# Attention denominators: running totals on GpSimd and on DMA, four banks for maxima, and two steps weighed in one stretch

**Trace summary.** The page is one execution under the profiler, slowest core; times in us unless marked ns, Lnnn a source line. Parts: engine busy times, 40 slices in busy tenths (PEclk is TensorE's granted clock), DMA queues, the critical chain, the costliest instruction groups (busy, mean ns, idle before and its releaser), DMA issues. The chain is left out here.

```text
span 3549.0 us, 63639 instructions
## 1 busy us (share of the span) xinstructions
PE 3203.9 (90%) x19253; PEld 1267.4 (36%) x19254; DVE 2145.8 (60%) x4127; ACT 1682.7 (47%) x3230; POOL 1860.5 (52%) x698
## 2 busy tenths in 40 slices
PE   6998998999989999999999999999999999777391
PEld 3444444444433333333333333333333333133150
DVE  4433433443457777777677776777777777167246
ACT  4222222222205666566566665656656666545012
POOL 2010010100026878779788787878878878733304
PEclk9999999999979999999999999999999999899695
DMA  5032140230361511221121122123112111053356
GB/s 181 30 136 71 48 157 32 86 126 24 114 186 52 166 46 40 67 67 46 43 72 46 38 69 50 39 65 76 43 41 70 46 37 46 23 194 125 139 174 207
DMA packets 192753, 294.73 MB, mean 83 GB/s; under 512 B 37311, under 2 KB 105841, under 8 KB 190770
## 3 DMA queue, kind: packets, MB, share of 16 engines
q1 hardware_dynamic: 179858, 244.67, 23.5%
q0 software_dynamic: 12576, 45.95, 3.8%
HBM read 174.92 MB, written 114.84 MB: 82 GB/s over the span
## 5 line engine op out<-in xcount | busy, mean ns | idle before, releaser
L1094 ACT ACTIVATE prob<-ps_score 128x512 f32<-128x512 f32 (+4 forms) x2432 | 1195.1, 567 | 640.9 <-PE ps_score L1009 510.6
L1125 DVE TENSOR_REDUCE part_cross<-ps_max 128x1 f32<-128x400 f32 (+1 forms) x2048 | 1040.6, 567 | 305.9 <-PE ps_max L992 301.0
L938 POOL TENSOR_TENSOR prob_sum<-prob_sum,prob 128x2048 f32<-128x2048 f32 x224 | 1014.9, 4531 | 35.5 <-ACT prob L1094 18.7
L992 PE MATMUL ps_max<-ks,qs 96*128 96x400 f16 (+5 forms) x2816 | 952.8, 342 | 18.7 <-DMA qs<-qc_scratch 16.2
L1009 PE MATMUL ps_score<-qs,ks 97*128 97x512 f16 (+4 forms) x2432 | 859.4, 368 | 39.6 <-DMA qs<-max_row 15.5
L1028 PE MATMUL ps_y<-prob,vs 128*32 128x512 f32 (+4 forms) x4864 | 613.4, 577 | 7.8 <-ACT prob L1094 4.2
L938 POOL TENSOR_TENSOR prob_sum<-prob 128x2048 f32<-128x2048 f32 x112 | 508.3, 4539 | 164.6 <-ACT prob L1094 164.6
L992 PEld LDWEIGHTS ps_max<-ks,qs 96*128 96x128 f16 x2816 | 273.0, 97 | 784.6 <-DVE part_cross L1125 412.5
L1125 DVE TENSOR_REDUCE part_self<-ps_max 128x1 f32<-128x512 f32 (+3 forms) x768 | 395.3, 552 | 211.1 <-PE ps_max L995 109.4
L1009 PEld LDWEIGHTS ps_score<-qs,ks 97*128 97x128 f16 (+1 forms) x2432 | 239.0, 99 | 295.0 <-ACT prob L1094 98.7
L603 DVE SCALAR_TENSOR_TENSOR strips<-ps,b_heads,strips 128x512 f16<-128x512 f32 (+1 forms) x160 | 110.2, 703 | 198.0 <-ACT strips L509 197.7
(11 more groups left out here) (242 smaller groups left out, 4017.6 us busy)
## 6 DMA issues: line engine op xcount, KB each, us to landing
ks<-kc_scratch SPq DMA_DIRECT2D x51, 400.2 KB, 5.8
rec<-rec_scratch SPq DMA_DIRECT2D x256, 64.0 KB, 2.1
qs<-qc_scratch SPq DMA_DIRECT2D x102, 128.0 KB, 7.2
vs<-vc_scratch SPq DMA_DIRECT2D x17, 768.0 KB
kc_scratch<-strips SPq DMA_DIRECT2D x32, 400.2 KB, 3.3
vc_scratch<-v_out SPq DMA_DIRECT2D x48, 256.0 KB, 2.3
qs<-q_scratch SPq DMA_DIRECT2D x96, 128.0 KB, 5.1
ks<-k_scratch SPq DMA_DIRECT2D x48, 256.0 KB, 4.9
```

Source lines behind the costliest of these rows:

```text
L938: pool.tensor_tensor(total, so_far, prob[:, s % PROBS], ALU.add).then_inc(prob_added, 1)
L992: last = pe.matmul(bank[:, 0:n_k], qs[a][p][0:HL, c, h, t * P:(t + 1) * P], ks[a][p][0:HL, h, k0:k0 + n_k], start=True, stop=True)
L1094: act.activation(prob[0:k, s % PROBS, h, f:BANK], ps_score[0:k, n % RING, f:BANK], ACT.Exp, scale=SCALE / WEIGHT ** 2).then_inc(prob_ready, 1)
L1125: dve.tensor_reduce(part[a][:, u, i:i + 1], bank[:, 0:n_k], AX.X, ALU.max).then_inc(max_done, 1)
```

**Starting point.**

- median of 3 runs: 3545.65 us
- profiled execution: 3550.68 us, span 3549.0 us
- TensorE busy: 3203.9 us (90%), granted clock 0.952
- VectorE busy: 2145.8 us (60%)
- GpSimd busy: 1860.5 us (52%)
- ScalarE busy: 1682.7 us (47%)
- attention steps with GpSimd sums: 1083.7 to 3087.1 us

**Reference program.**

```python
q, k, v = heads(x @ Wq + bq), heads(x @ Wk + bk), heads(x @ Wv + bv)      # 4 x 16 heads x 1024 x 32
att = where(causal, q @ k.T * 32 ** -0.5, -inf)
y = softmax(att) @ v
qc, kc, vc = heads(x @ Wcq + bcq), heads(ctx @ Wck + bck), heads(ctx @ Wcv + bcv)   # 1601 keys
y = y + softmax(qc @ kc.T * 32 ** -0.5) @ vc
y = merge_heads(y) @ Wp + bp
x = layernorm(x + y)
```

**Patch.** The two `prob_sum` buffers and the eighth slot of `prob` give way to two running totals per kind of attention, one for GpSimd and one for DMA. The exponentials of the first one or two steps of a sum are written straight into the totals (letters `p` and `d` in `PLAN`). Every later step is added to a total, by a GpSimd instruction (`P`) or by an accumulating DMA of 1 MB that GpSimd issues (`D`). A group so has 24 GpSimd additions (6 of them over cut tiles, that is 21 full tiles' worth), 7 DMA additions, and 7 products with ones, all over totals. These products go to a bank of the score ring (`den_item`), and the bank that they had goes to the maxima, which have four. The weighings of an even step and of the odd one after it are issued one behind the other. What is late in a group is done in the first slots of the next (`due`), and a group has as many slots as steps. The scaling of the outputs moves from GpSimd to VectorE. The diff, cut to this:

```diff
-        RING = 3
+        RING, SCORES = 4, 3
         ps_max = ctx.enter_context(nc.psum_tensor("ps_max", [P, RING, BANK], F32))
-        ps_score = ctx.enter_context(nc.psum_tensor("ps_score", [P, RING, BANK], F32))
+        ps_score = ctx.enter_context(nc.psum_tensor("ps_score", [P, SCORES, BANK], F32))
         ps_y = ctx.enter_context(nc.psum_tensor("ps_y", [P, BANK], F32))
-        ps_den = ctx.enter_context(nc.psum_tensor("ps_den", [P, BANK], F32))
...
-        PROBS, ADD_SLOTS = 8, 2
+        PROBS = 7
         prob = sb("prob", [P, PROBS, HG, BANK], F32)
-        prob_sum = sb("prob_sum", [P, ADD_SLOTS, HG, BANK], F32)
+        pool_sum, dma_sum = ([sb(f"{n}{a}", [P, HG, BANK], F32) for a in range(2)] for n in ("pool_sum", "dma_sum"))
...
+        weigh_slot = [s + (1 if steps[s][2] % 2 or s in last_step else 2) for s in range(STEPS)]
+        PLAN = {(0, CROSS): "pdPPDPPDPPDPP", (0, SELF): "pPPP",
+                (1, CROSS): "pdPPDPPDPPDPP", (1, SELF): "pdPPDPPP"}
+        role = [PLAN[c, a][kt] for c, a, kt, *_ in steps]
+        sums = {"p": pool_sum, "P": pool_sum, "d": dma_sum, "D": dma_sum}
+        pool_adds = [s for s in range(STEPS) if role[s] == "P"]
+        dma_adds = [[s for s in range(STEPS) if role[s] == "D" and sum_of[s] % 2 == a] for a in range(2)]
+        in_ring = [s for s in range(STEPS) if role[s] not in "pd"]
+
+        def opening(s):
+
+            return max(i for i in range(s + 1) if role[i] == role[s].lower())
+
+        def home(s):
+
+            if role[s] in "pd":
+                return sums[role[s]][sum_of[s] % 2]
+            return prob[:, in_ring.index(s) % PROBS]
 
         terms = []
         for n in range(SUMS):
-            s = min(i for i in range(STEPS) if sum_of[i] == n)
-            while s <= last_step[n]:
-                of = [s]
-                while whole(s) and len(of) < TERM_STEPS and of[-1] < last_step[n] and whole(of[-1] + 1):
-                    of.append(of[-1] + 1)
-                slot = of[-1] + (ADD_DELAY if len(of) > 1 else 1)
+            of_sum = [s for s in range(STEPS) if sum_of[s] == n]
+            latest = min([i for i in range(STEPS) if sum_of[i] == n + 2] + [STEPS + i for i in range(STEPS) if sum_of[i] == n + 2 - SUMS]) - 1
+            found = [(weigh_slot[s], (s,)) for s in of_sum if role[s] == "N"]
+            for letters, delay in (("pP", 3), ("dD", 4)):
+                of = tuple(s for s in of_sum if role[s] in letters)
+                if of:
+                    found.append((min(latest, weigh_slot[of[-1]] + (delay if len(of) > 1 else 0)), of))
+            found = [(max(slot for slot, _ in found), of) for _, of in found]
...
+        copy_slot = [weigh_slot[last_step[n]] for n in range(SUMS)]
+        rec_slot = [den_slot[n] + 2 for n in range(SUMS)]
+        scale_slot = [den_slot[n] + 6 for n in range(SUMS)]
+        SLOTS = STEPS
+        LATE = max(scale_slot) + 1 - STEPS
...
-            def add(g, j):
-
-                i, s = adds[j]
-                q, first_step = added.index(i), terms[i][0][0]
+            def add(g, s):
+
+                c, a, kt, f, *_ = steps[s]
+                k, total = keys(a, kt), sums[role[s]][sum_of[s] % 2]
                 pool.wait_ge(prob_ready, g * PROB_COUNT + (s + 1) * HG)
-                total = prob_sum[:, q % ADD_SLOTS]
-                if s == first_step + 1:
-                    so_far = prob[:, first_step % PROBS]
-                    if not (isinstance(g, int) and g == 0 and q < ADD_SLOTS):
-                        m = user_before(q, len(added), ADD_SLOTS)
-                        pool.wait_ge(den_done, g * TERMS + (added[m] + 1 - (TERMS if m < 0 else 0)))
+                if role[s] == "P":
+                    j = pool_adds.index(s)
+                    pool.wait_ge(pv_done, g * STEPS + (opening(s) + 1))
+                    if not (isinstance(g, int) and g == 0 and j == 0):
+                        pool.wait_ge(pool_added, g * len(pool_adds) + j)
+                    pool.tensor_tensor(total[0:k, :, f:BANK], total[0:k, :, f:BANK], home(s)[0:k, :, f:BANK], ALU.add)\
+                        .then_inc(pool_added, 1)
                 else:
-                    so_far = total
-                    pool.wait_ge(prob_added, g * ADDS + j)
-                pool.tensor_tensor(total, so_far, prob[:, s % PROBS], ALU.add).then_inc(prob_added, 1)
-
-            def scale(g, n):
-
-                c, a = n // 2, n % 2
-                pool.wait_ge(rec_loaded[a], g * (16 * HG * QC) + 16 * HG * (c + 1))
-                pool.wait_ge(y_copied, g * SUMS + (n + 1))
-                pool.tensor_tensor(y_raw[a][:, :], y_raw[a][:, :], rec[a][:, :], ALU.mult).then_inc(y_scaled, 1)
-                if a == SELF:
-                    pool.wait_ge(y_scaled, g * SUMS + (n + 1))
-                    if not (isinstance(g, int) and g == 0):
-                        pool.wait_ge(y_stored[c], g * 16)
-                    pool.tensor_tensor(y_out[c][:, :], y_raw[CROSS][:, :], y_raw[SELF][:, :], ALU.add).then_inc(y_sum, 1)
-
-            def body(g, p, ahead):
-                for s in range(SLOTS + 1):
+                    j, adds = dma_adds[a].index(s), len(dma_adds[a])
+                    pool.wait_ge(pv_done, g * STEPS + (opening(s) + 1))
+                    if not (isinstance(g, int) and g == 0 and j == 0):
+                        pool.wait_ge(dma_added[a], g * (16 * adds) + 16 * j)
+                    pool.sem_inc(dma_begun, 1)
+                    pool.dma_start(total[0:k, :, f:BANK], home(s)[0:k, :, f:BANK], accum_op=ALU.add)\
+                        .then_inc(dma_added[a], 16)
...
+                if role[of[-1]] == "P":
+                    pe.wait_ge(pool_added, g * len(pool_adds) + (pool_adds.index(of[-1]) + 1))
+                elif role[of[-1]] == "D":
+                    pe.wait_ge(dma_added[a], g * (16 * len(dma_adds[a])) + 16 * (dma_adds[a].index(of[-1]) + 1))
                 else:
                     pe.wait_ge(prob_ready, g * PROB_COUNT + (of[0] + 1) * HG)
-                    term = prob[:, of[0] % PROBS]
-                if i == first_term[n] and not (isinstance(g, int) and g == 0 and n == 0):
-                    pe.wait_ge(den_copied, g * SUMS + n)
+                term = home(of[0])
+                if i == first_term[n] and not (isinstance(g, int) and g + den_slot[n] // STEPS == G):
+                    wait_bank(pe, g + den_slot[n] // STEPS, den_item(n))
...
-            def body(g, p, ahead):
+            def body(g, p, ahead, late=False):
                 some_jobs, done = jobs if ahead else last_jobs, 0
-                for s in range(SLOTS):
-
-                    pieces = [lambda h=h: scores(g, p, s, h) for h in range(HG) if s < STEPS]
-                    if 0 < s <= STEPS:
-                        pieces.insert(HG - 1, lambda: weigh(g, p, s - 1))
-                    pieces += [lambda i=i: add_term(g, i) for i in range(TERMS) if terms[i][1] == s]
-                    start, upto = done, min(jobs_until[s], len(some_jobs))
-                    for i, piece in enumerate(pieces, 1):
-                        piece()
-                        while done < min(upto, start + ((upto - start) * i + len(pieces) // 3) // len(pieces)):
-                            job(g, p, done, some_jobs[done])
-                            done += 1
-                    while done < upto:
-                        job(g, p, done, some_jobs[done])
-                        done += 1
+                for s in range(LATE if late else SLOTS):
+                    start, upto = done, 0 if late else min(jobs_until[s], len(some_jobs))
+
+                    def some(part, parts):
+                        nonlocal done
+                        until = min(upto, start + ((upto - start) * part + parts // 3) // parts)
+                        for n in range(done, until):
+                            job(g, p, n, some_jobs[n])
+                        done = max(done, until)
+
+                    if not late:
+                        scores(g, p, s, 0)
+                    some(1, 6)
+                    if not late:
+                        scores(g, p, s, 1)
+                    some(2, 6)
+                    if not late:
+                        scores(g, p, s, 2)
+                    some(3, 6)
+                    for step, group in due(weigh_slot, s, g, late):
+                        weigh(group, p if step < s else 1 - p, step)
+                    some(4, 6)
+                    if not late:
+                        scores(g, p, s, 3)
+                    some(5, 6)
+                    for i, group in due(term_slot, s, g, late):
+                        add_term(group, i)
+                    some(6, 6)
...
+            def scale(g, n):
+
+                c, a = n // 2, n % 2
+                dve.wait_ge(rec_loaded[a], g * (16 * HG * QC) + 16 * HG * (c + 1))
+                dve.wait_ge(y_copied, g * SUMS + (n + 1))
```

(105 more changed lines are left out.)

64 lines of the change are left out of this document (20 added, 44 removed).

**Effect.** The kernel now needs 3.5% more time.

The changed kernel takes 3666.34 us in the median (3659.75 to 3678.29, 4 runs), against 3544.36 us before: a ratio of 1.0349 (95% interval 1.0319 to 1.0379). It is 122 us slower, where 165 us faster was forecast. The profiled execution has a span of 3676.7 us.

What follows compares the result with a forecast made beforehand. TensorE was taken to bound the attention stage, with GpSimd a close second limit. Gains of 100, 45 and 25 us, together 170 us, gave a forecast of 3,380 us, 8 times in 10 between 3,290 and 3,490 us.

Steps and rivals of the forecast that it cites:

- That TensorE sets the pace: Attention stage: TensorE is the limit, busy 390.40 of 400 us, against GpSimd 320.78, VectorE 294.45 and ScalarE 253.11.
- Fewer products with ones, 100 us: TensorE loses the products with ones of 10 single steps per group, 119.7 us over the run; 100 us counted.
- Pairing two weighings, 45 us: TensorE's 38 weighings per group fall into 20 stretches, sparing fixed parts: 30 to 60 us, 45 counted.
- The sum of 170 us: Whole run: 100 us from products with ones, 45 from paired weighings, 25 from dropped slots, together 170 us gained.
- VectorE gains some 5 us per group: Attention stage: VectorE's work grows by some 5 us per group and it stays under 90% busy.
- GpSimd as the second limit, close behind: Attention stage: GpSimd has about 102 us of work in a group that would last 117 us, close behind TensorE.
- The strongest way to the other side: Accumulating megabyte takes 15 us or more, GpSimd waits six times per group, kernel about 3,650 us; chance of slower 0.11.
- the twice 2.9 us: Accumulating transfers of 1 MB: even at twice 2.9 us per MB they fit the three steps (9 us) between two.
- The two slots at a group's end, 25 us: Two slots without scores at each group's end go, and TensorE's idle time partly with them: 25 us.

**Why the prediction was wrong.**

The forecast was 3,380 us (3,290 to 3,490), from 3545.65 us; measured were 3666.34 us. Main cause: the change moved the scaling of the outputs from GpSimd to VectorE, and there these instructions, with two inputs in SBUF, stood until a GpSimd addition that was running had ended. The last of the three per half of the queries, which sums the outputs, took 4.87 us in the median, where it takes 0.69 us when nothing is in its way. VectorE therefore freed no bank of row maxima for up to 10 us twice per group, and TensorE, which sets the pace, stood 227.6 us for it and ran at a granted clock of 0.92 instead of 0.99 in the stage. With the same instructions reading one SBUF tensor instead of two (the outputs neither scaled nor summed), everything else unchanged, the kernel took 3410.51 us: 256 us less, and TensorE stood 14.2 us for VectorE.

- **That TensorE sets the pace** held. With GpSimd's whole additions cut to an eighth of their columns and the scaling on GpSimd, TensorE was busy for 392.51 of 400 us at a clock of 0.99 and the kernel took 3368.00 us.
- **Fewer products with ones, 100 us** held as busy time of TensorE: the ten per group (119.7 us) went, the seven left took 120.6 us against 122.8 us before.
- **Pairing two weighings, 45 us**: held for the weighings themselves, 574.3 against 618.1 us of busy time with the scaling on GpSimd. It did not reach the time: TensorE's whole busy time fell by 16 us, and that kernel took 3541.15 us paired and 3533.83 us unpaired, while both stood for the GpSimd totals (94.1 and 83.3 us). What pairing is worth in a kernel without that wait was not measured. The Trainium skill, TensorEngine Tiling (Array Packing), Key Properties, says that changing the tiling mode drains TensorE; fewer changes with less busy time agree with it.
- **The sum of 170 us** was near what TensorE can give: 3546 - 3411 = 135 us with the VectorE instructions unhindered, 3546 - 3368 = 178 us with GpSimd nearly free as well.
- **"VectorE gains some 5 us per group" is the step that failed.** The step meant the added work, and that was 154.0 + 151.0 = 305 us in 16 groups, 19 us per group. The 5 us was about right for the instructions by themselves: 6 of 0.67 to 0.69 us, or 4 us. What was left out is the engine beside it. The profile before gave no such row, since VectorE then read PSUM for nearly all its attention work; but it showed GpSimd busy for 80% of the stage, nearly all of it additions, so that almost any VectorE instruction of the kind that they exclude must meet one. The Trainium skill, SBUF — State Buffer, section "SBUF: two separate sides", states the rule: VectorE and GpSimd share a pair of ports that one of them holds for a whole instruction, and a VectorE instruction with two SBUF inputs needs it against a GpSimd one that reads SBUF. The traces agree: 4.87 us beside whole additions of 4.5 to 4.8 us, still 4.53 us with an eighth of the elements, 0.69 us beside short additions, 0.69 us with one input. That it is the number of inputs and not the kind of operation rests on that section: the one-input instructions were also of another kind.
- **GpSimd as the second limit, close behind** held. With the VectorE instructions unhindered GpSimd was busy for 1397.71 of 1600 us, 87%, as in the forecast's 102 of 117 us, and TensorE stood 18.3 us before the products with ones. With the scaling on GpSimd (7.6 us more work per group, and 61.9 us in all of standing for the reciprocals) the kernel took 3541.15 us, no better than before; TensorE then stood 94.1 us. So moving the scaling away from GpSimd was worth about 130 us, and the standing behind the additions took back 256.
- **The strongest way to the other side**, with its 3,650 us, came near the measured time for the wrong reason. It had an accumulating megabyte at 15 us or more; the median was 7.4 us, and TensorE did not stop before the products over the DMA totals. The transfers took some 5 us of 16 engines' time each ((19.7% of 3676.7 - 3.8% of 3549.0) / 112), within the twice 2.9 us that the forecast allowed.
- **The two slots at a group's end, 25 us**: not measured by itself.

**What to carry to other kernels.**

Before moving work between VectorE and GpSimd, look at what the other of the two does at that moment and at where the operands lie: a short instruction with two SBUF inputs costs the rest of the GpSimd instruction beside it, here 4 us for 0.7 us of work, and two in a row cost two of them. VectorE work that reads PSUM, or one SBUF tensor in the form tried here, is not held up. A wait for a DMA in the order of an engine that feeds a ring costs as well: with short additions beside it VectorE stood 98.4 us for the reciprocals and TensorE 79.1 us for VectorE. Where an engine near the critical path feeds a ring, what counts is the longest time that it frees no bank (9.7 us here against four banks), not its busy share, which was only 82%.

**What the runs showed of the hardware that was not expected.**

- A 128x512 f32 VectorE instruction with two SBUF inputs, put beside back-to-back GpSimd additions of 4.53 us, took 4.87 us in the median, and one of 128x64 took 4.53 us in the median. Some GpSimd additions took about 4.83 instead of 4.53 us, in the changed kernel and just so where the scaling stood on GpSimd or read one input; in the kernel before none did. So these VectorE instructions are not what lengthens them; the cause is not shown.
- A reduction of the same 128x512 with one SBUF input took 0.69 us beside the same additions, with a spread of 4 ns. The reductions of maxima out of PSUM (128x400) took 0.56 us in the changed kernel and 0.57 us before.
- An accumulating DMA of 1 MB from SBUF to SBUF landed after 7.4 us in the median (6.9 at least, 23.2 at most), its issue on GpSimd taking 0.85 us; 112 of them in the kernel did not slow TensorE. The small store of the reciprocals landed after 4.6 us in the median instead of 1.4 us, but after 1.7 us in the kernel with the same transfers and the products with ones later, so the transfers alone do not set it.
- TensorE's granted clock, as a mean over 400 us, was 0.99 where it was busy for 392.51 us and 0.92 where it was for 355.28. The order is not strict: it was 0.97 at 370.41 us with the scaling on GpSimd, and 0.95 at 374.40 us with the weighings unpaired as well.
